# Loop bodies of six and eight spans in place of two and four, in a graph network on one core

### What does this kernel compute?

```python
h = relu(layernorm(x)); fwd = segment_sum(mlp(h[dst], h[src], e), dst); bwd = segment_sum(mlp(h[src], h[dst], e), src)
x = x + mlp(concat(fwd, bwd))                                   # block 0: "cell stage"
h = relu(layernorm(x)); x = x + segment_sum(h[src] * w, dst)    # block 1: "weighted sum"
h = relu(layernorm(x)); x = x + (1 + eps) * h + segment_sum(h[src], dst)   # block 2: "counted sum" l2
h = relu(layernorm(x))                                          # block 3: two GCN layers,
h = gcn(gcn(h, W1, b1), W2, b2); x = x + relu(h)                #   "counted sums" l3a and l3b
```

### Which lines change?

The weighted and counted sums loop over LAP = 6 spans per iteration: the weighted sum takes 7 iterations in place of 23, with 6 spans written out behind its loop in place of 2, and each counted sum takes 8 in place of 24. The cell stage loops over LOOP = 8 spans: 5 iterations in place of 11, with 8 spans behind in place of 4. The order of the work on each engine, its waits and its buffers stay the same.

```diff
-LOOP = 4
+LOOP = 8
+LAP = 6
...
 # weighted sum
                 def spans(eng, period):
 
-                    half_of[0] = 0
-                    period(0, 0)
-                    with eng.Fori(0, (SPANS - 3) // 2) as i:
-                        half_of[1] = i
-                        half_of[0] = i + 1
-                        period(i * 2 + 1, 1)
-                        period(i * 2 + 2, 0)
-                    half_of[1] = (LAST - 1) // 2
-                    half_of[0] = LAST // 2
-                    period(LAST - 1, 1)
-                    period(LAST, 0)
+                    def at(j, i=None):
+                        s = j if i is None else i * LAP + j
+                        half_of[j % 2] = j // 2 if i is None else i * (LAP // 2) + j // 2
+                        period(s, j % 2)
+
+                    at(0)
+                    with eng.Fori(0, (SPANS - 3) // LAP) as i:
+                        for j in range(1, LAP + 1):
+                            at(j, i)
+                    for s in range((SPANS - 3) // LAP * LAP + 1, SPANS):
+                        at(s)
...
 # counted sums
                 def spans(eng, first, step):
 
                     first(0, 0, 0)
-                    with eng.Fori(0, (SPANS - 1) // 2) as i:
-                        step(i * 2 + 1, 1, i)
-                        step(i * 2 + 2, 0, i + 1)
+                    with eng.Fori(0, (SPANS - 1) // LAP) as i:
+                        for j in range(1, LAP + 1):
+                            step(i * LAP + j, j % 2, i * (LAP // 2) + j // 2)
```

More of the change, by code:

```diff
@@ L77, in build @@
     assert PER * LANES == n_nodes and NC * COLS == n_edges
-    assert (SPANS - 1) % LOOP == 0 and SPANS > 2 * LOOP and UNITS % ROW_BUFFERS == 0 and UNITS == 25 and SPAN == 13
+    assert (SPANS - 1) % LAP == 0 and LAP % 2 == 0 and (SPANS - 1) % LOOP == 0 and SPANS > 2 * LOOP and UNITS % ROW_BUFFERS == 0 and UNITS == 25 and SPAN == 13
     assert TURNS_L * TURN == NB and NB % 2 == 0 and WINDOW % SIDE == 0 and PARTS == 3 and REST > 0
```

### What does the profiler show before the change?

How to read it: one execution, slowest core, us unless ns; L and a number is a source line. 1 busy time by engine, 2 the same in 40 slices (tenths; PEclk the granted TensorE clock), 3 DMA queues, 4 the chain that set the end, 5 groups by cost and what they waited for, 6 DMA issues and landing times. The chain is left out here.

```text
span 9327.2 us, 292454 instructions
## 1 busy us (share of the span) xinstructions
PE 8379.2 (90%) x93277; PEld 7029.9 (75%) x93277; DVE 6418.3 (69%) x15976; ACT 4634.2 (50%) x11254; POOL 3251.4 (35%) x3133
## 2 busy tenths in 40 slices
PE   0999999999999999999999995699996995997897
PEld 0777777777777777777777772588885995995797
DVE  5898999898998989999989982889887002001101
ACT  0677777777777777777777770344442000000000
POOL 0666666566666656666666620000000000000000
PEclk9999999999999999999999995799998997996898
DMA  5676666666676666666666731444443885883786
GB/s 142 178 188 180 186 180 190 181 181 178 180 188 180 185 176 193 180 184 179 192 179 184 189 105 30 125 134 141 136 136 110 295 294 190 294 294 104 235 294 230
DMA packets 1216785, 1707.27 MB, mean 183 GB/s; under 512 B 397357, under 2 KB 931869, under 8 KB 1212702
## 3 DMA queue, kind: packets, MB, share of 16 engines
q1 hardware_dynamic: 959896, 1472.75, 53.4%
q10 hardware_dynamic: 155458, 135.01, 5.5%
q0 software_dynamic: 100000, 81.80, 3.0%
HBM read 1272.19 MB, written 416.81 MB: 181 GB/s over the span
## 5 line engine op out<-in xcount | busy, mean ns | idle before, releaser
L705 POOL DMA_INDIRECT records<-raw,to_row x3125 | 3250.5, 1040 | 2170.6 <-DVE to_row L752 1313.8
L1102 PE MATMUL p_flow<-w,hidden 128*128 128x64 f32 x9604 | 1348.6, 284 | 73.1 <-ACT hidden L906 17.4
L953 ACT ACTIVATE counted<-p_count 128x512 fp8e4<-128x512 f32 x2401 | 1366.5, 616 | 21.1 <-PE p_count L1120 12.7
L1102 PEld LDWEIGHTS p_flow<-w,hidden 128*128 128x128 f32 x9604 | 1179.6, 193 | 254.6 <-ACT hidden L906 166.9
L1125 PE MATMUL p_fwd<-parts 128*96 128x272 bf16 x4802 | 1338.0, 280 | 0.0
L1120 PE MATMUL p_count<-parts,from_hot 128*128 128x256 bf16 x4802 | 1313.7, 274 | 7.0 <-DVE parts L822 4.0
L1093 PE MATMUL p_hidden<-tall,w_stack 80*128 80x512 f32 (+1 forms) x2450 | 1254.2, 593 | 36.2 <-issue 36.2
L1086 PEld LDWEIGHTS p_tall<-identity,rec 128*80 128x80 f32 x4802 | 554.0, 119 | 672.0 <-issue 664.9
L1124 PE MATMUL p_bwd<-parts,from_hot 128*128 128x113 bf16 x4802 | 1032.5, 215 | 0.0
L906 ACT ACTIVATE hidden<-p_hidden,b 128x512 f32<-128x512 f32 x1225 | 831.5, 679 | 375.0 <-PE p_hidden L1093 359.4
L832 DVE TENSOR_TENSOR total<-p_bwd,total 128x388 f32<-128x388 f32 x1225 | 677.4, 553 | 310.2 <-PE p_fwd L1125 222.9
(11 more groups left out here) (226 smaller groups left out, 14679.7 us busy)
## 6 DMA issues: line engine op xcount, KB each, us to landing
dst_row<-in_dst SPq DMA_DIRECT2D x625, 320.0 KB
l_piece<-counts SPq DMA_DIRECT2D x343, 476.0 KB
l3a_piece<-counts SPq DMA_DIRECT2D x343, 476.0 KB, 4.4
l3b_piece<-counts SPq DMA_DIRECT2D x343, 476.0 KB, 4.4
counts<-counted SPq DMA_DIRECT2D x1176, 136.0 KB
l_src_row<-src_rows SPq DMA_DIRECT2D x343, 448.0 KB, 4.5
src_row<-src_rows SPq DMA_DIRECT2D x1176, 128.0 KB
rec<-records SPq DMA_DIRECT2D x49, 2550.0 KB
```

Of the source, the lines that this page charges most:

```text
L705: nc.gpsimd.indirect_dma_start(out=records[z.k], out_offset=bass.IndirectOffsetOnAxis(ap=to_row[z.k][:, m, t:t + 1], axis=0), in_=raw[r][: ...
L953: nc.scalar.activation(counted[r][:, 2 * n:2 * n + 2, 0:MAIN], p_count[n][:, :].rearrange("p (b w) -> p b w", b=2), ACT.Copy, saturate=Tru ...
L1102: last = nc.tensor.matmul(p_flow[:, i * 2 * D:(i + 1) * 2 * D], hidden[q][:, i * P:(i + 1) * P], w2[:, :], start=False, stop=i == cells_in ...
```

### What were the times without the change?

| what | us |
|---|---|
| time, median of 3 (lowest to highest) | 9328.88 (9318.22 to 9331.82) |
| profiled execution, its time | 9329.05 |
| profiled execution, its span | 9327.2 |
| TensorE busy (matmul) | 8379.2 (90%) |
| VectorE busy | 6418.3 (69%) |
| ScalarE busy | 4634.2 (50%) |

### What happened to the run time?

Faster: a run takes 1.5% less time than it did.

The kernel after takes 9184.72 us (median of 4 runs, 9178.4 to 9190.58), the one before 9326.45 us beside it. The ratio is 0.9849, with a 95% interval of 0.9832 to 0.9866. The prediction was slower, 9355 us.

| stage (first matmul's start to last one's end) | before | after | difference |
|---|---|---|---|
| cell stage | 5380.8 | 5310.9 | -69.9 |
| weighted sum | 1227.5 | 1151.7 | -75.8 |
| counted sum l2 | 591.1 | 591.2 | +0.1 |
| counted sum l3a | 590.6 | 590.4 | -0.2 |
| counted sum l3b | 591.4 | 590.2 | -1.2 |

What follows compares the result with a forecast made beforehand. The prediction took TensorE to bound the cell stage and counted sums, and VectorE the weighted sum. Its terms, -83 - 31 + 140 = +26 us, gave 9355 us, with a range of 9300 to 9395 us.

Steps and rivals of the forecast that it cites:

- The counted sums, predicted +140 us: In three counted sums, 7 or 8 returns each would newly cost TensorE 6.2 us, as six-span bodies are fetched again: +140 us.
- the 6.2 us that the prediction put on one: Counted sums, per return: 3.66 us idle and 2 us of slower clock, a little more beside piece loads.
- The strongest counter-case of the prediction: Counted sums cost nothing if 636 matmuls stay or code arrives ahead: 9215 us; faster by over 0.2% had chance 0.26.
- The cell stage, predicted -31 us: In the cell stage, six returns fewer, each a 3.6 us TensorE gap plus 1.5 us of slower clock: -31 us.
- the gap of TensorE: In the cell stage, TensorE's idle time at each return of the loop: 3.6 us.
- The price of the clock: In the cell stage, the slower clock behind each TensorE gap, an estimate: 1.5 us per return.
- the 2 us that it named: Slower TensorE clock behind a weighted-sum return, the basis of the cell stage's 1.5 us and also charged to counted sums.
- The weighted sum, predicted -83 us: In the weighted sum, VectorE loses 5.2 us per return waiting for TensorE; 16 returns left out give -83 us.

### Why was the prediction wrong?

**The main cause of the 142 us.** TensorE's loop bodies in the cell stage and the weighted sum are too long to stay in the engine, and it fetches their code again at the returns to the loop's start. TensorE stands for 3 to 5 us and then runs at half clock for some us. The change leaves out six such returns in the cell stage (5380.8 to 5310.9 us, -70, 11.7 us each) and 16 in the weighted sum (1227.5 to 1151.7 us, -76, 4.7 us each). The counted sums, whose returns cost nothing before or after, stayed at 590 to 591 us each.

**The counted sums, predicted +140 us, measured 0.** This is the step that failed. The prediction saw that a return is free there because the body of two spans stays in TensorE, and that the weighted sum's body doesn't. It then took the new body of six spans, 636 matmuls, as nearer to the 828 that didn't stay than to the 212 that did. Two points only bracket a border; they don't say on which side a third one falls. Counted in full, with weight loads and control, the new body has 1322 instructions, and its branch takes 0.22 us, as with 442; the weighted sum's body of two spans has 1718. That length was the cause was shown with bodies of 8, 12 and 24 spans in the three sums (about 1760, 2640 and 5280 instructions): TensorE's code queue moved 53 packets in the first of them in place of 4, each return stopped TensorE for 3.4 to 4.3 us on average, and the sums rose by 28, 20 and 8 us at 5, 3 and 1 returns. That is 5.5 to 7.9 us for a return, so the 6.2 us that the prediction put on one was near; it was put on returns that are free. The strongest counter-case of the prediction, "the 636 matmuls still stay, 9215 us", was the real one and stood outside the range.

The Trainium skill, page "Advanced Engine Details and Errata", section "ISA Cache", gives TensorE 128 KB in lines of 16 KB or 256 instructions, which by my estimate is 2048 instructions. Its line size agrees with the 16 KB code packets of this trace (0.39 MB in 24). Taken as a border for loop bodies its size is too high here: bodies of 1718 instructions were fetched again at 65 of the 66 returns in three profiles, those of 1322 at none, and the measurement decides. At the one other return, with a branch of 0.24 us, 1718 instructions did stay; what drives them out at the rest is open.

**The cell stage, predicted -31 us, measured -70 us.** The count of returns, six fewer, and the two parts of a return's cost, a stop of TensorE and a slow stretch behind it, were right, and the gap of TensorE too (3.6 us predicted, 4.1 us of idle time measured). The price of the clock was mis-sized: 1.5 us per return predicted, 7.6 us measured, since the same matmuls were busy for 45.6 us less. The 1.5 us had been taken over from the weighted sum, where a few matmuls behind a gap were read: seven took 1.79 us in place of 0.97, which is 0.8 us, and no row that the prediction read shows the 2 us that it named. Over the whole weighted sum the same matmuls were busy for 19.2 us less at 16 returns fewer, 1.2 us each, so the figure fitted that stage and not this one. In the cell stage the granted clock stayed at half for 10 to 17 us behind each return, and TensorE, the bound there, has no slack to hide it. With bodies of 16 spans in place of eight another three returns fell away and the stage lost 32 us more (5344.9 to 5312.9 us), 10.7 each. The time behind a gap has to be read in the stage where the gap is, from its own clock, not only from its waits. The Trainium skill, page "TensorE: Matmul & The Clock Gate", section "What's actually happening", names the two levels 1.2 and 2.4 GHz; the trace agrees, with granted clocks of 0.5 and 1.0 and nothing between in its records.

**The weighted sum, predicted -83 us, measured -76 us.** Right in mechanism and nearly in size: VectorE is the bound, and it waits for TensorE only where the loop returns, 120.9 us in all before and 36.3 after. With TensorE's loop alone made long the sum took 1150.7 us, the same as with all engines' loops long; with the others' alone it stayed at 1229.4. Per return the new code costs a little more, since TensorE stops twice (3 us and 2.5 us) where it stopped once for 4. With the same loops behind a cell stage of four spans it stops once and the sum takes 1145.1 us, 82 us less than before: the 83 predicted. The double stop, which the code ahead of the loop brings, makes up the 7 us between forecast and measurement.

**What TensorE's own return is worth in the cell stage.** The prediction priced a return as TensorE's. With only TensorE's loop made long the cell stage gained nothing (5398.4 us, against 5397.7 with four spans on all engines), and with only the other engines' loops long the whole kernel gained nothing (9347.75 us, ratio 0.9995). Returns of the other engines alone held TensorE up as much, by 11.0 us against 8.8 us for its own, and returns made together cost no more than one. In the cell stage the gain needed both; in the weighted sum TensorE's loop was enough.

**The sum.** -70 - 76 + 0 makes -146 us, against -147.7 us in the profiled spans. The prediction's -83 - 31 + 140 had the sign wrong for one reason only, the +140 us; without that term it would have been -114, still short by the clock's price in the cell stage.

### What carries over to other kernels?

Count all instructions of a loop's body on each engine, and read the branch and the code queue's traffic at its returns: a body that stays in the engine returns for nothing, a longer one costs a stop and a slow stretch each time, so it pays either to keep the body short or to make it very long, and a body just past the border is the worst. Where the engines depend on each other as closely as in this cell stage, lengthen the loops of all engines together, or at least let them return at the same moment. Price a stop of TensorE with the clock behind it, and expect the same loop to vary by some us per return when code ahead of it changes length.

### What did the runs show of the hardware?

- TensorE's loop bodies of 442 and 1322 instructions returned in 0.2 us, with 3 or 4 code packets in 500 us or more; those of 1718 and more in 3.3 to 6.3 us, but for a single return in all the profiles, of 1718 instructions, with 0.24 us and no code packet in the 43 us behind it.
- VectorE's returns in the weighted sum were free with a body of 95 instructions. With 277 VectorE stood still one instruction behind the branch, six times for 1.65 us on average (9.9 us in all), and the smaller of the two code queues moved 42 packets over the sum in place of 4. It cost next to nothing, as TensorE was being waited for at the same returns: with VectorE kept at 95 instructions the sum took 1150.7 us against 1151.7.
- A stop of 3 to 5 us was followed by 10 to 17 us of half clock in the cell stage, but only by 3 to 7 us in the weighted sum.
- The unchanged loop of the weighted sum took 1266.3 us in place of 1227.5 when the cell stage's loop ahead of it held eight spans in place of four, 1.7 us more for each of 23 iterations. Which stop pattern appeared went with that length in all eight kernels: twice with eight spans in TensorE's cell loop, once with four or 16.
